# The norms' inverse roots in a joined attention run: Newton steps on VectorE in place of ScalarE's square roots

**Profile.** The page is one execution under the profiler, slowest core; times in us unless marked ns, Lnnn a source line. Parts: engine busy times, 40 slices in busy tenths (PEclk is TensorE's granted clock), DMA queues, the critical chain, the costliest instruction groups (busy, mean ns, idle before and its releaser), DMA issues.

```text
span 706.7 us, 15129 instructions
## 1 busy us (share of the span) xinstructions
PE 586.2 (83%) x5157; PEld 397.9 (56%) x5157; DVE 483.5 (68%) x1178; ACT 391.0 (55%) x827; POOL 229.5 (32%) x387
## 2 busy tenths in 40 slices
PE   5979899999975499285789998989899999853992
PEld 3756356656564399274346565645456655633992
DVE  5677878888547167686666766677687887471674
ACT  2556267777731165055366776667777777511650
POOL 5905600000003545205234334544223311035542
PEclk9999799999985699789899999999999999966997
DMA  3176754333020111204754434343434430111114
GB/s 94 3 251 172 179 144 97 74 70 69 3 60 23 39 35 39 75 0 119 183 147 102 99 70 116 82 111 86 121 76 93 107 70 3 30 49 43 35 40 134
DMA packets 56403, 59.04 MB, mean 84 GB/s; under 512 B 10344, under 2 KB 49160, under 8 KB 53160
## 3 DMA queue, kind: packets, MB, share of 16 engines
q1 hardware_dynamic: 52968, 52.56, 30.1%
q0 software_dynamic: 2496, 5.12, 2.4%
q10 hardware_dynamic: 864, 0.39, 0.2%
HBM read 38.92 MB, written 18.74 MB: 82 GB/s over the span
## 4 chain that ended last, share of the span: by engine, by line
PE 67%; DVE 11%; ACT 6%; issue 4%; DMA 4%; another core or an unknown queue 3%; POOL 3%; SPq 1%; ACTq 0%; DVEq 0%; POOLq 0%
PE bank L785 13%; PE bank L752 10%; PE bank L723 8%; PE bank L1319 6%; PE bank L1330 5%; PE bank L801 3%; PE bank L736 3%; PE bank L310 2%; PE bank L315 2%; PE bank L738 2%; ACT PR L881 2%; PE bank L815 2%; DMA QS<-MT 2%; DVE MN L957 1%
## 5 line engine op out<-in xcount | busy, mean ns | idle before, releaser
L881 ACT ACTIVATE PR<-bank 128x512 f32<-128x512 f32 (+1 forms) x384 | 208.2, 562 | 107.2 <-PE bank L752 98.7
L957 DVE TENSOR_REDUCE MN<-bank 128x2 f32<-128x512 f32 x256 | 167.8, 687 | 46.5 <-PE bank L723 44.9
L752 PE MATMUL bank<-QS,KS 128*128 128x256 bf16 (+1 forms) x768 | 141.1, 266 | 12.7 <-ACT PR L881 10.1
L785 PE MATMUL bank<-PR,VP 128*32 128x256 f32 (+1 forms) x1536 | 116.9, 377 | 2.5 <-POOL PR L1039 2.0
L723 PE MATMUL bank<-KS,QS 126*128 126x256 bf16 x512 | 102.2, 282 | 4.7 <-DVE MN L957 4.2
L944 DVE TENSOR_REDUCE MN<-bank 128x2 f32<-128x512 f32 (+1 forms) x96 | 64.4, 687 | 41.5 <-PE bank L738 40.9
L752 PEld LDWEIGHTS bank<-QS,KS 128*128 128x128 bf16 x768 | 70.0, 99 | 38.3 <-ACT PR L881 20.6
L1050 POOL COPY VP<-V 128x64 f32<-128x64 f32 x64 | 15.0, 240 | 155.8 <-PE bank L785 155.8
L723 PEld LDWEIGHTS bank<-KS,QS 126*128 126x128 bf16 x512 | 43.2, 104 | 39.5 <-DVE MN L957 22.0
L1319 PE MATMUL bank<-PR 128*128 128x128 f32 x368 | 54.5, 293 | 12.1 <-ACT PR L1349 7.5
L1330 PE MATMUL bank<-W,PR 128*128 x368 | 53.7, 288 | 10.7 <-issue 9.1
(11 more groups left out here) (284 smaller groups left out, 957.2 us busy)
## 6 DMA issues: line engine op xcount, KB each, us to landing
QS<-q_parts SPq DMA_DIRECT2D x66, 192.0 KB
KS<-k_parts SPq DMA_DIRECT2D x66, 192.0 KB
q_parts<-QP SPq DMA_DIRECT2D x24, 192.0 KB, 4.8
k_parts<-KP SPq DMA_DIRECT2D x10, 384.0 KB, 5.1
q_parts<-QP SPq DMA_DIRECT2D x24, 128.0 KB, 4.7
W<-in_w SPq DMA_DIRECT2D x1, 2048.0 KB, 12.9
hat_rows<-HAT SPq DMA_DIRECT2D x8, 256.0 KB, 3.3
XT<-moe_out SPq DMA_DIRECT2D x8, 256.0 KB, 3.6
```

The lines of the kernel that those rows point to most:

```text
L752: last = pe.matmul(d, KS[:, bass.ds(slot_of(b) + n * S + kt * P, P)], QS[:, bass.ds(slot_of(b) + n * S + lo, S - lo)], start=True, stop=True)
L785: last = pe.matmul(bank[4 if q < 2 else 7][32 * j:32 * j + 32, lo:S], VP[:, (kt * H + h) * 32:(kt * H + h + 1) * 32], PR[:, (n % 8) * CH + ...
L881: act.activation(PR[:, (n % 8) * CH:(n % 8) * CH + w], bank[2 + n % 2][:, 0:w], ACT.Exp, scale=HEAD_SCALE).then_inc(s["exped"], 1)
L957: dve.tensor_reduce(out=o, in_=bank[n % 2][:, :].rearrange("p (t k) -> p t k", k=S), axis=AX_X, op=ALU.max, negate=True).then_inc(s["maxed ...
```

**Old kernel.**

| what | value |
|---|---|
| median of 3 executions | 712.19 us (704.78 to 714.65) |
| the profiled execution: own time, span | 708.4 us, 706.7 us |
| PE busy | 586.2 us (83%) |
| DVE busy | 483.5 us (68%) |
| ACT busy | 391.0 us (55%) |
| POOL busy | 229.5 us (32%) |
| chain that ended last | PE 67%, DVE 11%, ACT 6%, issue 4%, DMA 4% |
| the same chain from 396 to 412 us, its ACT lines | L568 8.0%, L574 8.0%, L881 5.5%, L570 1.8% |
| the four detours of ScalarE (L568 to L574) begin at | 399.4, 432.8, 468.1 and 505.6 us |

**Task.**

```python
x = x + attn_a(layernorm(x))          # one head of 128, causal
x = x + ffn(layernorm(x), ...)        # first feed-forward layer
x = x + attn_b(layernorm(x), ...)     # 16 heads of 8, causal, RMS norms on q and k
x = x + ffn(layernorm(x), ...)        # second feed-forward layer
# ffn itself: 16-head attention without a mask on a second norm, then a mixture of 8 experts
def _layernorm(x, g, b):              # inside ffn
    mu = mean(x); var = var(x)
    return (x - mu) * rsqrt(var + 1e-5) * g + b
```

**Patch.** In the joined run ScalarE no longer computes the two roots of each group, and no longer changes its table. VectorE puts both arguments side by side (8 columns: 4 tiles, 2 roots), takes a first guess of the inverse root from the bits of the number, and makes three Newton steps, in slots 7, 8 and 9. The root `c` is the argument times its inverse root. The other norms of the kernel keep ScalarE's roots. `marked` lets an instruction raise VectorE's own semaphore, and `marks` waits for it.

```diff
+HALVED = 0x5F3759DF
+        ROOT, RINV, RTMP = (sb(n, [P, 8]) for n in ("ROOT", "RINV", "RTMP"))
@@ next_act
             if n == 6:
-                c = next_chunk(b, 4)
-                if c is not None:
-                    lo, hi = 4 * c, 4 * c + 4
-                    act.activation(TABLE[:, 0:1], EPS[:, 0:1], ACT.Sqrt)
-                    act.wait_ge(s["var"], c + 1)
-                    act.activation(tok["c"][:, lo:hi], tok["var"][:, lo:hi], ACT.Sqrt, bias=EPS[:, 2:3],
-                                   scale=1.0 + LN_EPS).then_inc(s["std"], 1)
-                    act.activation(tok["std"][:, lo:hi], tok["var"][:, lo:hi], ACT.Sqrt, bias=EPS[:, 0:1])\
-                        .then_inc(s["std2"], 1)
-                    act.activation(TABLE[:, 1:2], EPS[:, 0:1], ACT.Exp)
@@ next_dve
+                v, y, h = ROOT[:, :], RINV[:, :], RTMP[:, :]
+
+                def towards_root():
+                    marks()
+                    marked(dve.tensor_tensor(h, y, y, ALU.mult))
+                    marks()
+                    marked(dve.scalar_tensor_tensor(out=h, in0=h, scalar=-0.5, in1=v, op0=ALU.mult, op1=ALU.mult))
+                    marks()
+
                 if n == 5:
                     marks()
-                    dve.tensor_scalar(var, var, 1.0 / P, None, ALU.mult).then_inc(s["var"], 1)
+                    marked(dve.tensor_scalar(var, var, 1.0 / P, None, ALU.mult))
+                if n == 6:
+                    marks()
+                    dve.tensor_scalar(v[:, 0:4], var, 1.0 + LN_EPS, LN_EPS * LN_EPS, ALU.mult, ALU.add)
+                    marked(dve.tensor_scalar(v[:, 4:8], var, LN_EPS, None, ALU.add))
+                    marks()
+                    marked(dve.tensor_scalar(y.bitcast(I32), v.bitcast(I32), 1, None, ALU.arith_shift_right))
+                    marks()
+                    marked(dve.tensor_scalar(y.bitcast(I32), y.bitcast(I32), -1.0, float(HALVED), ALU.mult, ALU.add))
+                if n in (7, 8):
+                    towards_root()
+                    marked(dve.scalar_tensor_tensor(out=y, in0=h, scalar=1.5, in1=y, op0=ALU.add, op1=ALU.mult))
                 if n == 9:
-                    dve.wait_ge(s["std2"], c + 1)
-                    dve.reciprocal(rt, c_)
-                    marked(dve.reciprocal(rstd, std))
+                    towards_root()
+                    dve.scalar_tensor_tensor(out=rt, in0=h[:, 0:4], scalar=1.5, in1=y[:, 0:4], op0=ALU.add, op1=ALU.mult)
+                    marked(dve.scalar_tensor_tensor(out=y[:, 4:8], in0=h[:, 4:8], scalar=1.5, in1=y[:, 4:8],
+                                                    op0=ALU.add, op1=ALU.mult))
                 if n == 10:
                     marks()
-                    dve.tensor_tensor(c_, c_, rstd, ALU.mult).then_inc(s["rescaled"], 1)
+                    marked(dve.tensor_tensor(c_, v[:, 0:4], rt, ALU.mult))
                     ln_hat(dve, s, X, True, lo, lo + 2)
+                    marks()
+                    dve.tensor_tensor(c_, c_, y[:, 4:8], ALU.mult).then_inc(s["rescaled"], 1)
```

More of the change, by code:

```diff
@@ L188, in hybrid_block_kernel @@
                      "tile1 slot1 sums gids pair1 pair_sums ids x_t x_tb x_k w1 up mid relu down y xu back0 back1 back2 back3 done")
-        s_next = dict(var=pa["var"], std=pa["std"], std2=pa["q_ev"], rescaled=pa["k_ev"], hat=pa["hat"], xt_ps=pa["xt_ps"],
+        s_next = dict(rescaled=pa["k_ev"], hat=pa["hat"], xt_ps=pa["xt_ps"],
                       xt=pa["xt"], q_ps=pa["q_ps"], k_ps=pa["k_ps"], v_ps=pa["v_ps"], v_ev=pa["v_ev"], qa=pa["scored"],
@@ L625, in next_dve @@
                 me, ve, mo, vo = (st[:, :, i] for i in (1, 2, 4, 5))
-                ta, tb, mean, var, c_, rt, std, rstd = (tok[x][:, lo:hi] for x in
-                                                        ("a", "b", "mean", "var", "c", "rt", "std", "rstd"))
+                ta, tb, mean, var, c_, rt = (tok[x][:, lo:hi] for x in ("a", "b", "mean", "var", "c", "rt"))
+                v, y, h = ROOT[:, :], RINV[:, :], RTMP[:, :]
[5 more added lines that the diff above has]
+                    marks()
                 if n == 0:
```

**Effect.** The edit hardly moved the run time (+0.42%).

The kernel became a little slower: the ratio of the time after to the time before is 1.0042, 95% interval 1.0022 to 1.0063, which is 3.0 us of 709.95 us (1.6 to 4.5 us). Over 35 executions each, the medians are 709.95 us before and 713.64 us after; they lie further apart than the 3.0 us because they count all executions, while the ratio leaves out those in a slower state that this chip is sometimes in. The profiled execution after took 709.1 us, its span is 707.4 us.

A forecast was written before the change was run, and what follows sets the result against it. The prediction took TensorE to set the pace, with slack for ScalarE and VectorE. From a median of 712.2 us, 10 off and 5 back gave 5 net; with the profiled 708.4 and lowest 704.8 us, it chose 706.5 us, range 699 to 713.

The forecast's parts named there:

- Taking the detour out gives at most 10 us: ScalarE's four breaks from exponentials for table loads and square roots, about 3.4 us each; removing them saves at most 10 us.
- that loss for one stretch, at 1.5 us: After TensorE's longest wait on the exponential, granted clock 0.62 for 4.1 us, costing about 1.5 us more.
- About 1.2 us a group comes back, 5 us in all: Added small VectorE operations, nearly all in slots 6 to 9, hold up the scores about 1.2 us a group, some 5 us.
- The 2.3 us of VectorE work that was put down for a group: 15 small chained VectorE operations replace two reciprocals, about 150 ns each: 2.3 us a group, 9 us in all.
- TensorE's slack of two banks hides part of it: TensorE can go two banks ahead of VectorE's maxima, so part of the 2.3 us a group is hidden.
- The new stops will not bring the clock down: TensorE's stops from the added VectorE work are shorter than the old ones and should not lower the clock.
- The way to the other side: VectorE limits slots 6 to 10; groups pay 2.3 us and more; about 713 us or above; slower by over 2%: 0.03.

**Why the prediction was wrong.**

The forecast was 5 us faster, 706.5 us. The main cause of the measured 3.0 us loss is that the Newton steps stand in VectorE's queue between the maxima that TensorE waits for, and cost more than ScalarE's detour had. Take the four stretches of 16 slots in which a group is prepared (batches 4, 6, 8 and 10). There the kernel took 78.0 us before, 80.5 us with the change, and 69.9 us with neither the square roots nor the Newton steps: 8.1 us gained and 10.7 us lost. (The kernel with neither still makes the first guess.) These are sums from one trace of each kernel. The timed executions agree with them in sign: the kernel with neither took 0.992 of before, 5.7 us less (2.2 to 9.3 us), and about 8.7 us less than the changed kernel.

*Taking the detour out gives at most 10 us.* The mechanism was right, and the total was near, in part by luck. TensorE's wait on the exponential fell from 8.5 us to 0.6 us. The gain is 8.1 us: 3.9 us less idle time of TensorE (11.3 to 7.5 us), where the prediction counted the whole 8.5 us of waits, and 4.2 us less busy time (66.6 to 62.4 us). The second part is the clock. In three of the four stretches it was granted at 0.91 or 0.92 on average, after stops of 1.9 to 2.7 us, and with the detour and the steps both gone it was 1.00 in all. The prediction counted that loss for one stretch, at 1.5 us. The stops themselves were worth less than the wait lines say, since TensorE then waits elsewhere: in the kernel with neither, 3.0 us on the normalized tiles and 3.2 us on GpSimd's masks, against 0.2 and 2.0 us before. In batch 4, where the stop was 1.4 us and the clock stayed full, taking the detour out gave nothing (16.1 and 16.2 us).

*About 1.2 us a group comes back, 5 us in all.* This step failed. The Newton steps cost 10.7 us, 2.7 us a group on average: 1.1, 1.9, 5.4 and 2.3 us in batches 4, 6, 8 and 10. Of the 10.7 us, 7.3 us are idle time of TensorE (7.5 us without the steps, 14.8 us with them), already more than the 5 us; 3.3 us are longer busy time, 2.6 us of it in batch 8, where the clock fell.

The 2.3 us of VectorE work that was put down for a group took undisturbed durations, and most of the steps' operations did have them. But the steps read two inputs from SBUF (the memory on the chip), and some ran beside GpSimd: an operation on eight columns took 1.01 us until GpSimd's instruction ended, and such holds added 3.7 us to the steps of all four groups. With the same number of chained operations, but one input each, none was held and the stretches took 75.8 us, 4.7 us less. How much of this is the holds is not settled. In batches 4 and 6 the stretches were 0.9 and 0.6 us shorter at the same full clock; most of the rest is batch 8, whose clock was low in one trace and full in the other, and the timed kernels differ by 2.7 us with intervals that overlap.

The Trainium skill, SBUF — State Buffer, section "Who interferes with whom", says that a VectorE instruction with two SBUF inputs contends with a GpSimd instruction that reads SBUF, that the pair of ports they share is an exclusive lock, so that the one that issues second blocks, and that `tensor_reduce` on trn2 never contends. The traces agree: 1.01 us for the two-input operation, 0.16 us for the reduction in its place beside the same GpSimd operation.

*TensorE's slack of two banks hides part of it.* The slack was counted on the maxima alone. The steps also end in the normalized tiles of slot 12, and there TensorE waited 6.0 us in four stops, against 0.2 us before. With the transposition two slots later this wait vanished, waits on maxima rose from 4.9 to 10.7 us, and the kernel took 1.0044 of before, no less than the 1.0042 with the change. So the wait mostly changed its name, which fits VectorE's queue as the limit; whether this wait has a cost of its own is not shown. With ScalarE's table changes put back beside the Newton steps, the stretches took 80.9 us against 80.5 us, so TensorE's waits on VectorE already cover the time of the table changes.

*The new stops will not bring the clock down.* In batch 8 they did. TensorE waited 1.46 us on a maximum and 2.16 us on the tiles, the clock was 0.55 from 474.5 to 482.0 us, a transposition of four tiles took 1.09 us in place of 0.63 us, and the stretch went from 21.1 to 24.1 us. That one stretch lost 3.0 us, more than the 2.6 us of all four together. With the table changes put back beside the steps the clock fell in batch 8 again (0.79 in that stretch); in the other three stretches it was full in both kernels.

*The way to the other side* (VectorE is the limit in slots 6 to 10, every group pays the full 2.3 us and some more, about 713 us) is what happened in sum, 2.7 us a group. Group by group it is not: in the causal batches 4 and 6 part was hidden (1.1 and 1.9 us), and without a mask batch 10 paid 2.3 us and batch 8 5.4 us, with its fall of the clock. For the batches without a mask the trace before would have given this as an estimate: half a batch, 8 slots, takes about 8.3 us, so slots 6 to 9 take some 4.2 us, and they already hold four maxima of 0.69 us, the packing and the division, about 3.9 us together; 2.3 us more cannot be hidden in the 0.3 us that is left. The prediction averaged VectorE's load over 12 us in place of reading it in these four slots.

Last, it started from a median of three executions, 712.2 us, where that of 35 is 709.95 us.

**What to carry to other kernels.**

When work moves from one engine's queue to another's, add it to the load of the receiving engine in the very slots where it lands, not to its average, and follow the moved result to its consumer too. Small chained operations cost their place in the queue: here the ten operations of the Newton steps cost 10.7 us over four groups, more than the 8.1 us that two changes of ScalarE's table and two roots a group had cost. Before putting two-input VectorE operations on a critical chain, look for GpSimd instructions in the same slots: a 0.17 us operation took 1.01 us, until its neighbour ended. And count a stop of TensorE twice, as idle time and as the clock that may fall after it: taking three such falls away was worth 4.2 us of the 8.1 us.

**What the runs showed of the hardware.**

In the kernel before, a change of ScalarE's table and back took 3.3 us, from the start of the first table load to the next exponential (399.41 to 402.70 us), for two loads of 1.28 us and the four small operations, with gaps of at most 0.02 us, also between the exponential before it and the first load. The Trainium skill, ScalarE: Activation LUTs, section "What ACT_TABLE_LOAD costs", gives about 1283 ns for the load, which the trace confirms, and about 1380 ns for a drain with it, 2.66 us for each switch. By that two switches would take about 5.3 us, an estimate from the page's figure; here no such drain shows, and the measurement decides.

The same VectorE operation with two inputs, on 128x8 numbers, took 0.17 us in eight of its twelve executions and 0.55, 0.55, 1.01 and 1.02 us in the other four; each of these four ended 0.02 us after a GpSimd instruction that had started before it.
